# A table of tokens per expert tile from bf16 one-hot products with two column sets, joined on VectorE

## The chip, the core and the metric

The kernel runs on one core of a Trainium2 chip. The core has five engines that run their own instruction streams: TensorE (PE in the profile) for matrix products, VectorE (DVE), ScalarE (ACT), GpSimd (POOL) and SyncE (SP), whose queue issues most DMAs. They wait for each other on semaphores. The metric is the device time of one launch in microseconds, lower is better.

## The reference, cut to what matters

Four stages stand one after the other, each followed by a residual sum and a layer norm, on 4 x 1024 tokens of width 128: softmax attention, a switch layer with eight experts (each token goes to one), linear attention, and a second expert layer with two experts per token and two shared ones. The change lies in the first expert layer:

```python
logits = t @ switch_w + switch_b
route_prob = softmax(logits)
route_prob_max = max(route_prob, axis=-1)
routes = argmax(route_prob, axis=-1)
for e in range(8):
    h = gelu(t @ w1[e] + b1[e])
    y = h @ w2[e] + b2[e]
    out = where(routes == e, y, out)
out = out * route_prob_max[:, None]
```

## The kernel before

The 4096 tokens lie in 32 tiles of 128 (`TILES`, `P`). The kernel does not run every expert over every token. `route(0)` on DVE finds each token's expert, ranks the tokens of each expert, and gives each token a place in a sorted list in which every expert starts at a multiple of 128; 39 tiles of 128 places (`RTILES[0]`) are enough, and 40 (`LISTED`) are listed. `experts(0)` then works through the sorted tiles, one expert each: GpSimd fetches the 128 token rows of a tile from DRAM by an indirect DMA (`fetch`, L716), TensorE turns them (L1006), multiplies by the first weights (L1013) and the second (L1024), ScalarE applies the gelu (L1264), DVE copies the expert's weights (L1594), the turned rows (L1601) and adds the second bias (L1605), and GpSimd stores the rows to their tokens' places by another indirect DMA (`put`, L723). GpSimd issues eight fetches ahead (`XS_RING`) and then a store and a fetch in turn.

The indirect DMAs need a table: which token stands at place p of tile n. `fetch_at` holds the token number plus one (row 0 of the DRAM array is zero, for unused places), `put_at` the token number, or a dump row for unused places. The table is made from one-hot products. From each token's position, DVE takes the tile (`pos_tilef`) and the row in it (`pos_row`). `in_list` (L1543) is 1 where a token's tile equals the column, 128 partitions x 32 token tiles x 40 columns. `token_in` (L1547) is `in_list` times the token number plus one. `in_row` (L1551) is the one-hot of the row, 128 columns for each of 32 token tiles, made in four pieces (`ONE_HOTS`), each with its own step of the semaphore `row_step`. `list_tokens` on TensorE (L996) adds up 32 products, `in_row` of a token tile as weights and `token_in` of it as 40 moving columns, in fp32, in one PSUM bank. It waits for `token_in` and, every eight products, for the next piece of one-hots.

While TensorE works at that, DVE goes on in its own program order with the table of experts per tile (L1556 to L1563). Then it waits for the list (`listed`) and makes `fetch_at`, `unused`, `dump_at` and `put_at` from the PSUM bank (L1568 to L1573), each a step of `fetch_step`. GpSimd waits for step 1 before its first fetch and for step 4 before its first store. DVE then takes the sum and reciprocal for the gates (L1578, L1579) and enters `experts(0)`. Constants (`row_no`, `list_no`, `token_no`, `dump_no`) come from GpSimd's iotas (L694), long before. ScalarE, in its own order, takes the exponentials of the gates (L1277) and enters `experts(0)`.

Of the kernel before, what the change touches and what calls it, by code (L numbers as in the profile page):

```python
# [15 lines left out]
BF16 = mybir.dt.bfloat16  # L16
I32 = mybir.dt.int32
U32 = mybir.dt.uint32
ALU = mybir.AluOpType
ACT = mybir.ActivationFunctionType  # L20
AX = mybir.AxisListType

P = 128
BATCH, SEQ, D = 4, 1024, 128
TOKENS = BATCH * SEQ
TILES = TOKENS // P
# [22 lines left out]
DUMP = 2 * TOKENS  # L49
# [5 lines left out]
LISTED = RTILES[0] + 1  # L55
# [115 lines left out]
def program(nc, x, xT, wqT, wkT, wvT, woT, bq, bk, bv, bo, sw, swb, w1_0, w2_0, b2_0,  # L171
            wqkv, wout, rw, rb, w1_1, w2_1, b2_1, sw1, sw2, sb2, out, split_d, x1_d, xs_d, ys_d):
    with ExitStack() as ctx:
# [3 lines left out]
        def sem(name):  # L177
            return ctx.enter_context(nc.semaphore(name))
# [73 lines left out]
        def part(cols):  # L252
            taken[0] += cols
            assert taken[0] <= ARENA
            return arena[:, taken[0] - cols:taken[0]]
# [16 lines left out]
        token_no = listing[5][:, 0:TILES]  # L272
# [26 lines left out]
        in_list, token_in = (part(TILES * LISTED).rearrange("p (t n) -> p t n", t=TILES) for _ in range(2))  # L299
        in_row = v_all[:, :].rearrange("p (t n) -> p t n", t=TILES)  # L300
        unused, dump_at = part(LISTED), part(LISTED)
# [80 lines left out]
        x1_stored, numbered = sem("x1_stored"), sem("numbered")  # L382
        list_step, row_step, listed, fetch_step = (sem(n) for n in ("list_step", "row_step", "listed", "fetch_step"))
# [189 lines left out]
        def _(pool):  # L573
# [118 lines left out]
            for to, pattern, base, step in ((row_no, [[1, P]], 0, 0), (list_no, [[1, LISTED]], 0, 0),  # L692
                                            (token_no, [[P, TILES]], 1, 1), (dump_no, [[P, LISTED]], DUMP + 1, 1)):
                nc.gpsimd.iota(to, pattern, base=base, channel_multiplier=step, allow_small_or_imprecise_dtypes=True)\  # L694
                    .then_inc(numbered, 1)
# [14 lines left out]
            def fetch_experts():  # L710
# [17 lines left out]
                pool.wait_ge(fetch_step, 4)  # L728
# [23 lines left out]
            pool.wait_ge(fetch_step, 1)  # L752
# [37 lines left out]
        def _(pe):  # L790
# [198 lines left out]
            def list_tokens():  # L989

                for t in range(TILES):
                    if t == 0:
                        pe.wait_ge(list_step, 2)
                    if t % (TILES // ONE_HOTS) == 0:
                        pe.wait_ge(row_step, 1 + t // (TILES // ONE_HOTS))
                    last = mm(banks[2][:, 0:LISTED], in_row[:, t, :], token_in[:, t, :], start=t == 0, stop=t == TILES - 1)  # L996
                last.then_inc(listed, 1)
# [144 lines left out]
        def _(act):  # L1142
# [130 lines left out]
            def gate_exps(l):  # L1273

                act.wait_ge(route_step[l], EXP_STEP[l])
                exponent = (r_exp, r_exp1)[l]
                nc.scalar.activation(exponent, exponent, ACT.Exp).then_inc(gate_exp[l], 1)  # L1277

            mix(0)
            gate_exps(0)  # L1280
            experts(0)
# [55 lines left out]
        def _(dve):  # L1337
# [151 lines left out]
            def route(l):  # L1489
# [49 lines left out]
                if l == 0:  # L1539
                    step(ts(pos_tile, pos[0][:, :], 7, None, ALU.arith_shift_right))  # L1540
                    step(nc.vector.tensor_copy(pos_tilef, pos_tile))
                    dve.wait_ge(numbered, 4)
# [4 lines left out]
                    tt(token_in, in_list, token_no.unsqueeze(2).to_broadcast([P, TILES, LISTED]), ALU.mult)\  # L1547
# [18 lines left out]
                if l == 0:  # L1566
                    dve.wait_ge(listed, 1)
                    nc.vector.tensor_copy(fetch_at, banks[2][:, 0:LISTED]).then_inc(fetch_step, 1)  # L1568
                    ts(unused, banks[2][:, 0:LISTED], 0.5, None, ALU.is_lt).then_inc(fetch_step, 1)
                    dve.wait_ge(fetch_step, 2)  # L1570
                    tt(dump_at, unused, dump_no, ALU.mult).then_inc(fetch_step, 1)
                    dve.wait_ge(fetch_step, 3)
                    stt(put_at, banks[2][:, 0:LISTED], -1.0, dump_at, ALU.add, ALU.add).then_inc(fetch_step, 1)  # L1573
                    dve.wait_ge(fetch_step, 4)
# [216 lines left out]
```

## Time and profile before

| | us |
|---|---|
| median of 3 runs | 1461.62 (1459.88 to 1462.35) |
| profiled execution, its own time | 1461.68 |
| its span in the trace | 1459.1 |
| TensorE busy | 1247.4 |
| DVE busy | 1051.6 |
| ScalarE busy | 864.8 |
| GpSimd busy | 386.0 |

Times in the trace count from the span's start. The place of the change is the stretch from about 795 to 815 us. Busy shares say which engine works much over the whole program; what a short stretch is worth is read from the chain of waits and the order of time there.

### The profile page before, as it was taken

To read this page: it belongs to the slowest core of one execution; us is meant where nothing else is said; L and a number is where in the kernel's file an instruction comes from. 1 tells how busy PE (TensorE), PEld (TensorE's weight loads), DVE (VectorE), ACT (ScalarE), POOL (GpSimd) and SP (SyncE) were. 2 spreads that over 40 slices of the span, in tenths; PEclk is the share of its full clock that TensorE was granted. 3 is DMA by queue.
4 is the path that set the end of the run, shared out by engine and by line. 5 is a ranking of instruction groups with operands and counts; after the bars stand their busy time and mean duration, and the time that the engine had idled before them with its cause. 6 is when DMAs were issued, how large, how long until landed. Compare 5 with 4: busy or idle time off the path is not lost.

```text
span 1459.1 us, 29896 instructions
## 1 busy us (share of the span) xinstructions
PE 1247.4 (85%) x9568; PEld 636.7 (44%) x9569; DVE 1051.6 (72%) x1840; ACT 864.8 (59%) x1427; POOL 386.0 (26%) x435
## 2 busy tenths in 40 slices
PE   6279999999999999999985888289997988899990
PEld 4022222222222222223244887145556433699970
DVE  7589999999999999999736343669997411345548
ACT  5158888888888888888873244432224434455553
POOL 5100000000000000000220577156760077344443
PEclk9579999999999999999996799589998899999995
DMA  5300000000000000004152112500000011122223
GB/s 166 116 23 23 21 13 17 23 23 23 23 23 18 12 19 23 23 24 172 59 124 66 33 51 50 197 1 0 1 0 1 4 53 49 54 62 61 64 87 116
DMA packets 53023, 70.06 MB, mean 48 GB/s; under 512 B 8142, under 2 KB 41167, under 8 KB 52411
## 3 DMA queue, kind: packets, MB, share of 16 engines
q1 hardware_dynamic: 44010, 49.57, 10.3%
q0 software_dynamic: 8048, 18.83, 4.7%
q8 instruction: 71, 1.16, 0.3%
q10 hardware_dynamic: 864, 0.26, 0.1%
q14 instruction: 30, 0.24, 0.0%
HBM read 41.64 MB, written 26.68 MB: 47 GB/s over the span
## 4 chain that ended last, share of the span: by engine, by line
PE 56%; ACT 15%; issue 11%; DVE 7%; POOL 7%; DMA 2%; SPq 1%; ACTq 1%; DVEq 1%; POOLq 0%
PE sums L849 14%; ACT xa L1193 11%; PE pair L819 7%; PE pair L872 7%; PE pair L1013 5%; PE pair L1024 4%; PE pair L1072 4%; PE pair L1106 3%; PE pair L1098 3%; POOL arena L763 3%; DVE arena L1377 2%; POOL arena L716 2%; ACT o_rows L1147 1%; PE turn L833 1%; DVE arena L1645 1%
## 5 line engine op out<-in xcount | busy, mean ns | idle before, releaser
L1377 DVE TENSOR_REDUCE arena<-pair 128x2 f32<-128x1024 f32 x512 | 610.5, 1221 | 47.9 <-PE pair L819 34.7
L1193 ACT ACTIVATE xa<-pair 128x1024 f32<-128x1024 f32 x512 | 519.7, 1022 | 110.6 <-PE pair L872 101.4
L849 PE MATMUL sums<-xa,arena 128*32 128x256 f32 x4096 | 327.8, 392 | 11.8 <-ACT o_rows L1147 9.4
L819 PE MATMUL pair<-arena 48*128 48x512 bf16 x1024 | 203.4, 395 | 46.1 <-DMA arena<-split_parts 19.9
L1264 ACT ACTIVATE arena<-pair,arena 128x128 f32<-128x128 f32 x440 | 125.8, 368 | 156.6 <-PE pair L1013 153.0
L872 PE MATMUL pair<-arena 50*128 50x512 bf16 x1024 | 200.7, 389 | 2.2 <-DVE arena L1377 1.7
L849 PEld LDWEIGHTS sums<-xa,arena 128*32 128x32 f32 x4096 | 80.9, 108 | 155.7 <-issue 145.8
L1013 PE MATMUL pair<-arena 128*128 128x128 f32 x880 | 125.3, 287 | 22.0 <-DVE arena L1601 15.3
L636 POOL CAST arena<-arena 128x16 bf16<-128x16 f32 x32 | 6.3, 196 | 510.5 <-DVE arena L1385 510.5
L872 PEld LDWEIGHTS pair<-arena 50*128 50x128 bf16 x1024 | 49.1, 92 | 198.0 <-issue 114.0
L1013 PEld LDWEIGHTS pair<-arena 128*128 128x128 f32 x880 | 109.9, 196 | 33.1 <-DVE arena L1601 18.4
L1024 PE MATMUL pair<-w_s,arena 128*128 x880 | 117.3, 277 | 1.0 <-ACT arena L1264 1.0
L819 PEld LDWEIGHTS pair<-arena 48*128 48x128 bf16 x1024 | 49.6, 94 | 139.0 <-ACT xa L1193 91.7
L1024 PEld LDWEIGHTS pair<-w_s,arena 128*128 128x128 f32 x880 | 107.8, 193 | 1.3 <-issue 1.3
L740 POOL DMA_INDIRECT routed_outputs<-arena,home x71 | 68.4, 963 | 96.1 <-DVE arena L1605 93.7
L707 POOL DMA_INDIRECT sorted_rows<-xa,pos x64 | 61.3, 959 | 88.5 <-DVE arena L1556 68.8
L1594 DVE COPY arena<-w_s 128x516 f32 x112 | 50.0, 446 | 34.8 <-issue 26.4
L1072 PE MATMUL pair<-arena,upto 128*128 128x432 f32 (+1 forms) x192 | 69.0, 497 | 6.3 <-POOL arena L763 6.3
L1605 DVE TENSOR_TENSOR arena<-pair,b_s 128x128 f32<-128x128 f32 x110 | 31.9, 290 | 58.0 <-PE pair L1024 55.7
L763 POOL TENSOR_TENSOR arena<-arena,v_one 128x1152 f32<-128x1152 f32 x32 | 71.1, 2223 | 2.5
L1320 ACT ACTIVATE arena<-pair,sw_s 128x512 f32<-128x512 f32 x64 | 42.7, 687 | 48.8 <-PE pair L1098 48.8
L1098 PE MATMUL pair<-v_all,sw_s 128*128 128x512 f32 (+1 forms) x128 | 65.3, 614 | 0.8 <-DVE arena L1605 0.6
(225 smaller groups left out, 1383.3 us busy)
## 6 DMA issues: line engine op xcount, KB each, us to landing
arena<-split_parts SPq DMA_DIRECT2D x64, 96.0 KB
arena<-routed_outputs SPq DMA_DIRECT2D x24, 256.0 KB, 3.1
sorted_rows<-xb POOLq DMA_DIRECT2D x3, 1548.0 KB, 11.9
arena<-sorted_rows SPq DMA_DIRECT2D x72, 64.5 KB
w_s<-in_w SPq DMA_DIRECT2D x2, 2064.0 KB, 7.7
arena<-split_parts SPq DMA_DIRECT2D x64, 64.0 KB
w_s<-in_w SPq DMA_DIRECT2D x2, 2048.0 KB, 12.5
split_parts<-xa SPq DMA_DIRECT2D x8, 384.0 KB, 3.8
```

Source lines behind the costliest of these rows:

```text
L740: nc.gpsimd.indirect_dma_start(ys_d, bass.IndirectOffsetOnAxis(home[k % HOMES][:, 0:1].bitcast(U32), 0), ys[k % TILE_SET], None).then_inc( ...
L763: nc.gpsimd.tensor_tensor(kv[r].rearrange("p (h i j) -> p h i j", h=HEADS, i=HD), phi[r][:, D:2 * D].rearrange("p (h i) -> p h i", h=HEADS ...
L819: last = mm(pairs[pair][:, u, :], q_rows[r][at, t, m * P:(m + 1) * P], k_rows[r][at, t, half * BLOCK:(half + 1) * BLOCK], start=True, stop ...
L849: last = mm(sums_bank[VPAD * h:VPAD * (h + 1), cols], v_quad[r][:, kt, h, :], probs[:, (2 * a + t) % 4, u, cols], start=kt == 0 and part = ...
L872: last = mm(pairs[score_pair(first, s)][:, u, :], k_rows[r][at, t, kt * P:(kt + 1) * P], q_rows[r][at, t, half * BLOCK:(half + 1) * BLOCK] ...
L1013: last = mm(banks[2 + p][:, f * P:(f + 1) * P], w1_now[p][:, f * P:(f + 1) * P], xsT[p], start=True, stop=True)
L1024: last = mm(banks[4 + p][:, 0:D], hT[p][:, f * P:(f + 1) * P], w2_s[:, bass.ds(e * (FC * D) + f * D, D)], start=f == 0, stop=f == FC - 1)
L1072: last = mm(banks[3 * stream + k][:, 0:(h1 - h0) * HV], sums[:, :], kv[n % 4][:, h0 * HV:h1 * HV], start=begin, stop=True, skip_group_chec ...
L1098: mm(banks[u % 4], sw1_s[:, s, f * P:(f + 1) * P], xT_all[:, bass.ds(g * BLOCK, BLOCK)], start=True, stop=True).then_inc(sh_made.sem, 1)
L1193: nc.scalar.activation(probs[:, (2 * a + t) % 4, :, :].rearrange("p u n -> p (u n)"), pairs[score_pair(first, 2 * a + t)][:, :, :].rearran ...
L1264: last = nc.scalar.activation(hT[p][:, f * P:(f + 1) * P], banks[2 + p][:, f * P:(f + 1) * P], gelu, bias=w1_now[p][:, FF + f:FF + f + 1])
L1377: nc.vector.tensor_reduce(half_max[r][:, m, 2 * t:2 * t + 2, half:half + 1], pairs[pair][:, :, :], AX.X, ALU.max, negate=True)\
```

## The change

The token number t x 128 + p + 1 is no longer summed as one fp32 column set. The moving columns become two sets of 40 in bf16: one holds the token tile's number plus one (`tile_no`), the other the place in the tile, which is the partition (`token_p`, one column). Both are small integers. The first set is made by DVE as before, the second by ScalarE from `in_list` with a per-partition scale. `in_row` is written as bf16 too. TensorE's 32 products then have bf16 operands and 80 columns. Behind the list DVE joins the two sums: 128 x the tile part + 1 - 128 + the place, at least 0 for the fetch. So the tail has seven instructions where it had four, the fetch waits for step 3 and the first store for step 7. TensorE also waits for the new semaphore `token_step`, and GpSimd makes one more constant. The core of the diff:

```diff
-        token_no = listing[5][:, 0:TILES]
+        tile_no = listing[5][:, 0:TILES]
+        token_p = listing[5][:, TILES:TILES + 1]
...
-        in_list, token_in = (part(TILES * LISTED).rearrange("p (t n) -> p t n", t=TILES) for _ in range(2))
-        in_row = v_all[:, :].rearrange("p (t n) -> p t n", t=TILES)
-        unused, dump_at = part(LISTED), part(LISTED)
+        in_list = part(TILES * LISTED).rearrange("p (t n) -> p t n", t=TILES)
+        token_in = part(TILES * LISTED).bitcast(BF16).rearrange("p (t s n) -> p t s n", t=TILES, s=2)
+        in_row = v_all[:, 0:TOKENS // 2].bitcast(BF16).rearrange("p (t n) -> p t n", t=TILES)
+        token_up, unused, dump_at = part(LISTED), part(LISTED), part(LISTED)
...
-                                            (token_no, [[P, TILES]], 1, 1), (dump_no, [[P, LISTED]], DUMP + 1, 1)):
+                                            (tile_no, [[1, TILES]], 1, 0), (token_p, [[0, 1]], 0, 1),
+                                            (dump_no, [[P, LISTED]], DUMP + 1, 1)):
...
-                pool.wait_ge(fetch_step, 4)
+                pool.wait_ge(fetch_step, 7)
...
-            pool.wait_ge(fetch_step, 1)
+            pool.wait_ge(fetch_step, 3)
...
                         pe.wait_ge(list_step, 2)
+                        pe.wait_ge(token_step, 1)
...
-                    last = mm(banks[2][:, 0:LISTED], in_row[:, t, :], token_in[:, t, :], start=t == 0, stop=t == TILES - 1)
+                    last = mm(banks[2][:, 0:2 * LISTED], in_row[:, t, :], token_in[:, t, :, :].rearrange("p s n -> p (s n)"),
+                              start=t == 0, stop=t == TILES - 1)
...
             gate_exps(0)
+            act.wait_ge(numbered, 5)
+            act.wait_ge(list_step, 1)
+            nc.scalar.activation(token_in[:, :, 1, :], in_list, ACT.Copy, scale=token_p).then_inc(token_step, 1)
...
-                    tt(token_in, in_list, token_no.unsqueeze(2).to_broadcast([P, TILES, LISTED]), ALU.mult)\
+                    tt(token_in[:, :, 0, :], in_list, tile_no.unsqueeze(2).to_broadcast([P, TILES, LISTED]), ALU.mult)\
...
-                    nc.vector.tensor_copy(fetch_at, banks[2][:, 0:LISTED]).then_inc(fetch_step, 1)
-                    ts(unused, banks[2][:, 0:LISTED], 0.5, None, ALU.is_lt).then_inc(fetch_step, 1)
+                    tile_part, row_part = banks[2][:, 0:LISTED], banks[2][:, LISTED:2 * LISTED]
+                    ts(token_up, tile_part, float(P), 1.0 - P, ALU.mult, ALU.add).then_inc(fetch_step, 1)
+                    dve.wait_ge(fetch_step, 1)
+                    tt(token_up, token_up, row_part, ALU.add).then_inc(fetch_step, 1)
                     dve.wait_ge(fetch_step, 2)
+                    ts(fetch_at, token_up, 0.0, None, ALU.max).then_inc(fetch_step, 1)
+                    ts(unused, token_up, 0.5, None, ALU.is_lt).then_inc(fetch_step, 1)
+                    dve.wait_ge(fetch_step, 4)
                     tt(dump_at, unused, dump_no, ALU.mult).then_inc(fetch_step, 1)
-                    dve.wait_ge(fetch_step, 3)
-                    stt(put_at, banks[2][:, 0:LISTED], -1.0, dump_at, ALU.add, ALU.add).then_inc(fetch_step, 1)
-                    dve.wait_ge(fetch_step, 4)
+                    ts(token_up, token_up, 0.0, None, ALU.max).then_inc(fetch_step, 1)
+                    dve.wait_ge(fetch_step, 6)
+                    stt(put_at, token_up, -1.0, dump_at, ALU.add, ALU.add).then_inc(fetch_step, 1)
+                    dve.wait_ge(fetch_step, 7)
```

On ScalarE the row of instructions between the exponentials of the gates and the first gelu of the experts reads so before (each kernel has its own line numbers, the names are the memories written and read):

```order
L1147 ACTIVATE arena<-pair 128x512
L1277 ACT_TABLE_LOAD
L1277 ACTIVATE arena<-arena 128x256
L1264 ACT_TABLE_LOAD
L1264 ACTIVATE arena<-pair,arena 128x128 x4
```

and so with the change:

```order
L1153 ACTIVATE arena<-pair 128x512
L1283 ACT_TABLE_LOAD
L1283 ACTIVATE arena<-arena 128x256
L1289 ACTIVATE arena<-arena,max_store 128x32x40
L1270 ACT_TABLE_LOAD
L1270 ACTIVATE arena<-pair,arena 128x128 x4
```

The new instruction (L1289) stands ahead of the gelu's table load, which now follows it.

On DVE the end of the expert table, the tail behind the list and the gates stand so before (`arena` holds the small routing memories, `max_store` the constants, `fetch_at` and `put_at`, `pair` the PSUM bank):

```order
L1563 SCALAR_TENSOR_TENSOR tile_expert<-arena 1x40
L1568 CAST max_store<-pair 128x40
L1569 TENSOR_SCALAR arena<-pair 128x40
L1571 TENSOR_TENSOR arena<-arena,max_store 128x40
L1573 SCALAR_TENSOR_TENSOR max_store<-pair,arena 128x40
L1578 TENSOR_REDUCE arena<-arena 128x32
L1579 RECIPROCAL gate<-arena 128x32
```

and so with the change:

```order
L1572 SCALAR_TENSOR_TENSOR tile_expert<-arena 1x40
L1578 TENSOR_SCALAR arena<-pair 128x40
L1580 TENSOR_TENSOR arena<-arena,pair 128x40
L1582 TENSOR_SCALAR max_store<-arena 128x40
L1583 TENSOR_SCALAR arena<-arena 128x40
L1585 TENSOR_TENSOR arena<-arena,max_store 128x40
L1586 TENSOR_SCALAR arena<-arena 128x40
L1588 SCALAR_TENSOR_TENSOR max_store<-arena 128x40
L1593 TENSOR_REDUCE arena<-arena 128x32
L1594 RECIPROCAL gate<-arena 128x32
```

The write of `fetch_at` (`max_store`) is the first instruction of the tail before (L1568) and the third now (L1582), and three more stand in the tail.

## Rows read from the trace of the kernel before

**Rows 1.** Page: the span of the profiled execution.

```profile
span 1459.1 us, 29896 instructions
```

**Rows 2.** Chain of waits, 770 to 950 us: start us, us, what.

```profile
799.78 13.86 PE pair L996 x64
...
916.22 0.30 DVE arena L1605
...
917.32 0.96 POOL routed_outputs L723
```

**Rows 3.** Order of time, GpSimd: start, us, operation, count, [idle before, releaser]; below, each line's durations (ns).

```profile
827.92 1.00 POOL L723 DMA_INDIRECT routed_outputs<-arena,max_store  x1 [0.30 <-issue]
...
830.50 1.00 POOL L723 DMA_INDIRECT routed_outputs<-arena,max_store  x1 [0.30 <-issue]
...
L716 POOL DMA_INDIRECT arena<-normed_rows,max_store x40: 940/968/1107, 814.8 to 907.2; - x40
...
L723 POOL DMA_INDIRECT routed_outputs<-arena,max_store x39: 964/989/1074, 825.2 to 917.3; - x39
```

**Rows 4.** Order of time, 795 to 819 us; last, line L1551 as in rows 3.

```profile
795.38 1.49 DVE L1543 TENSOR_TENSOR arena<-max_store,arena 128x1280 f32<-128x1280 f32 x1
...
798.42 4.62 DVE L1551 TENSOR_TENSOR v_all<-max_store,arena 128x1024 f32<-128x1024 f32 x4
...
799.78 13.85 PE L996 MATMUL pair<-arena,v_all 128*128 128x40 f32 x64 [11.02 <-DVE v_all L1551]
...
804.72 0.19 DVE L1563 SCALAR_TENSOR_TENSOR tile_expert<-arena 1x40 int32<-1x40 f32 x1
813.74 0.20 DVE L1568 CAST max_store<-pair 128x40 int32<-128x40 f32 x1 [8.83 <-PE pair L996]
...
814.08 0.20 DVE L1571 TENSOR_TENSOR arena<-arena,max_store 128x40 f32<-128x40 f32 x1
814.31 0.20 DVE L1573 SCALAR_TENSOR_TENSOR max_store<-pair,arena 128x40 int32<-128x40 f32 x1
...
814.82 1.04 POOL L716 DMA_INDIRECT arena<-normed_rows,max_store  x1 [53.04 <-DVE max_store L1573]
...
818.09 0.29 DVE L1601 COPY arena<-pair 128x128 f32<-128x128 f32 x1 [1.16 <-PE pair L1006]
...
L1551 DVE TENSOR_TENSOR v_all<-max_store,arena x4: 1217/1218/1219, 798.4 to 801.8; 128x1024 f32<-128x1024 f32 x4
```

**Rows 5.** Lines L996 and L962: duration ns min/median/max, first and last start; L962's stretch.

```profile
L996 PE MATMUL pair<-arena,v_all x64: 403/414/416, 799.8 to 813.2; 128*128 128x40 f32 x64
...
L962 PE MATMUL pair<-router_w,arena x8: 361/361/380, 782.2 to 783.7; 128*128 128x8 f32 x8
...
782.18 1.87 PE L962 MATMUL pair<-router_w,arena 128*128 128x8 f32 x8 [0.69 <-ACT arena L1147]
```

**Rows 6.** Stretches: us, busy of PE PEld DVE ACT POOL, granted clock, DMA share, GB/s.

```profile
799.70:813.70 14.00, 13.85 (x64) 13.73 (x64) 5.04 (x9) 0.00 (x0) 0.00 (x0) 0.50 0.00 0
...
820.00:822.00 2.00, 1.54 (x8) 1.14 (x8) 0.30 (x2) 1.14 (x4) 1.70 (x2) 0.50 0.22 66
822.00:824.00 2.00, 2.00 (x18) 2.00 (x18) 0.71 (x2) 1.05 (x4) 1.39 (x3) 0.94 0.12 33
```

**Rows 7.** ScalarE: order of time, and one line's group on the page.

```profile
778.03 0.60 ACT L1147 ACTIVATE arena<-pair 128x512 f32<-128x512 f32 x1 [0.56 <-PE pair L924]
778.52 1.25 ACT L1227 ACTIVATE xa<-arena,shift,rstd 128x128 f32<-128x128 f32 x3
...
787.50 1.28 ACT L1264 ACT_TABLE_LOAD   x1
820.55 1.14 ACT L1264 ACTIVATE arena<-pair,arena 128x128 f32<-128x128 f32 x4 [31.77 <-PE pair L1013]
...
L1193 ACT ACTIVATE xa<-pair 128x1024 f32<-128x1024 f32 x512 | 519.7, 1022 | 110.6 <-PE pair L872 101.4
```

**Rows 8.** Order of time, SyncE's queue: the last store of normed rows.

```profile
779.80 0.36 SPq L522 DMA_DIRECT2D normed_rows<-xa  x1
```

More of the change, by code:

```diff
@@ L382, in program @@
         x1_stored, numbered = sem("x1_stored"), sem("numbered")
+        token_step = sem("token_step")
         list_step, row_step, listed, fetch_step = (sem(n) for n in ("list_step", "row_step", "listed", "fetch_step"))
@@ L1541, in route @@
                     step(nc.vector.tensor_copy(pos_tilef, pos_tile))
-                    dve.wait_ge(numbered, 4)
+                    dve.wait_ge(numbered, 5)
                     tt(in_list, list_no.unsqueeze(1).to_broadcast([P, TILES, LISTED]),
```

## The prediction

> **What bounds the kernel now.** I read the page first, for the span of 1459.1 us [rows 1]. The busy shares there are means over the whole program and do not help, because the change touches one short place. So I followed the chain of waits through that place [rows 2]. From 799.78 to 813.63 us the chain is one line, L996: 32 products that list the tokens of each expert tile, recorded as 64. Ahead of it stands the DVE work that makes its operands, behind it a short DVE tail, then GpSimd's first indirect fetch at 814.82 [rows 4]. After that GpSimd issues one indirect DMA after the other: 0.97 to 0.99 us each at the median and 0.30 between, so a pair (one store, one fetch) takes 830.50 - 827.92 = 2.58 us [rows 3]. 79 of them (40 and 39) fill the time from 814.82 to the end of the last at 917.32 + 0.96 = 918.28 almost without a gap, and what follows starts when they end [rows 2, 3]. So the whole rest of the program hangs on the first fetch: what the listing gives, the end of the program gets.
>
> Then the order of time in the listing [rows 4]. The reader should see three things. DVE makes the one-hots in four pieces (798.42 to 803.04), and TensorE starts on the first at 799.78. TensorE needs 13.85 us for work that DVE delivers in 4.62, so TensorE is the bound. DVE goes on with the expert table, starts the table's last instruction (L1563) at 804.72, and then sits idle for 8.83 us until TensorE is done. With DVE's own work as it is, that idle time is all this change can win.
>
> **The products.** A run of n products costs (n - 1) starts plus one duration. For L996: (13.85 - 0.414) / 63 = 0.213 us from start to start. The router's products, with 8 columns instead of 40, give (1.87 - 0.361) / 7 = 0.216 [rows 5]. Both stand at a granted clock of 0.50, which is the 1.2 GHz level [rows 6]. The number of columns makes no difference, so the load of 128 weight columns sets the pace: it runs beside the product before it. A change from 40 to 80 columns is then free as long as the columns take less time than the weights.
>
> What one bf16 product costs is shown by no row of this shape. Upper end: not cheaper than one fp32 record, 0.213, but one record per product, 32 instead of 64. Lower end: half of it, 0.107, if one record of fp32 carries two passes over the weights and bf16 one. I take 0.107: before, each product stands as two records, and the rows of 8 and 40 columns say that weights alone are paid for. Then eight products take 8 x 0.107 = 0.86 us, less than the 1.15 us of one piece of one-hots (4.62 / 4), and TensorE waits for DVE. The last piece is there at 803.04. TensorE started 0.14 us after the first piece (798.42 + 1.218 = 799.64 against 799.78), so it ends at 803.04 + 0.14 + 7 x 0.107 + 0.414 = 804.34, and DVE saw the end of the list 0.11 us late (813.63 against 813.74): 804.45. DVE itself is free only at 804.72 + 0.23 = 804.95 (0.23 is its step from one dependent instruction to the next, 814.08 to 814.31) [rows 4]. So DVE's table is next late, with 0.5 us to spare, and the tail begins at 804.95 instead of 813.74: **-8.79 us**. At the upper end TensorE sets the pace: 799.78 + 31 x 0.213 + 0.414 + 0.11 = 806.9, which is 2.0 us later: -6.8. The two ends differ so little because the DVE cover begins at 0.150 us per product ((804.95 - 799.78 - 0.52) / 31).
>
> One rule of the Trainium skill speaks against 0.107. "TensorE: Matmul & The Clock Gate", Part 3, The mechanism, says that a weight load overlaps matmuls in flight only when they use other row groups; here all use all 128 rows. By that rule of the Trainium skill weights and columns would add up, an estimate of (128 + 80) / 1.2 = 173 ns per product, the list would be seen done at 805.7, and the program would take 1454.1. This trace does not agree: 8 and 40 columns, which by the rule would differ by two times 32 columns in each record (53 ns), cost 0.216 and 0.213 [rows 5].
>
> **Operands.** DVE's products for the list keep their number and size: one of 1280 elements for the tile number, as long as the mask of that size, 1.49 us, and four of 1024 into bf16. Their inputs stay fp32, so I leave them at 1.49 and 1.218; bounds are below, as a rival. The second column set is made by ScalarE from the same mask: 1280 elements. ScalarE's rows give 0.60 us for 512 and 1.022 for 1024 elements, 0.82 ns each, so 1.23 for 1280, and about 0.13 more for a per-partition scale (three instructions with such operands take 1.25, 0.42 each, where 0.60 - 384 x 0.82 ns = 0.28 is left for 128 elements without) [rows 7]. It starts when the mask is done at 796.87 and ends at about 798.3. TensorE cannot start before the first one-hots at 799.64, so 1.3 us of DVE work hide it; without that cover it would cost up to 1.4. ScalarE has nothing else to do: it is idle from 788.78 to 820.55 [rows 7]. The order shows that the table load for the expert stage (1.28 us) moves behind this instruction, from 787.50 to about 798.3; its first user comes 12 us later even if that moves up by 8.3. The fifth iota on GpSimd lies at 761 us, where the engine then waits for 53 us.
>
> **The tail.** Before, the first of four instructions released the fetch. Now it is the third of seven, and the second and third wait for the one ahead: 2 x 0.23 = **+0.46 us**. If the fetch waited for all of the tail, it would be three steps more, +0.69. What GpSimd needs after its release stays: 814.82 - 813.94 = 0.88, much as at the end of the stage, where it starts 0.80 after the DVE row at 916.22 ends [rows 2, 3]. Behind the longer tail on DVE stand the sum and the reciprocal of the gates and the first staging copy, up to 0.69 later, where TensorE's first transposition, which waits for the fetch's landing, is 0.46 later. DVE then waits 1.16 us for that transposition (L1601) [rows 4], so 0.23 of it is used up and nothing more. The stores' wait goes to the seventh step; the first store comes 10 us later.
>
> **Sum.** -8.79 + 0.46 = -8.33. The profiled execution took 1461.68 (span 1459.1 and 2.58 around it), the median of the timed runs is 1461.62, so the two bases agree. 1461.68 - 8.33 = 1453.35, rounded 1453.4. The layer-1 call of the router has no list and is not touched.
>
> **Rivals.**
> *The products are no cheaper each* (0.213): worked out above, -6.8 + 0.46, so 1455.3. For it: no bf16 row with 128 full weight columns and few matmul columns stands in the trace. Against: the two records.
> *TensorE's clock comes later in the expert stage.* It was still 0.50 from 820 to 822 us, after the stage had begun near 817.6, and 0.94 from 822 to 824 [rows 6]. At 0.50 a tile costs about 1.9 us up, 1.9 down (7 x 0.213 + 0.42) and 0.4 for the transposition (one record alone, 0.361 to 0.414 [rows 5]), 4.2 in all, against GpSimd's 2.58: each further tile at half clock costs 1.6. One or two: 1455.0 to 1456.6.
> *Slower than before* is the same mechanism carried on: from the sixth further tile (8.33 / 1.6 = 5.2) the gain is gone, and with all 39 tiles at half clock the time would be about 1453.4 + 62 = 1516. For it: TensorE has half as many records ahead of the stage. Against it: the 13.85 us of records left the clock at 0.50 all along, and the stage still stood at 0.50 from 820 to 822, so it now begins from the same level [rows 6]. The Trainium skill ("TensorE: Matmul & The Clock Gate", Part 1) says that the throttled state is the default and activity releases it; by that rule the list itself would have come to full clock, and the shorter list would be a loss for the stage. These rows do not agree for this list.
> *bf16 output makes DVE faster.* If the one-hots and the mask product took half (4 x 0.61 + 0.75 = 3.2 us less), TensorE would set the pace: start 798.4, done by 798.4 + 31 x 0.107 + 0.52 = 802.2, 2.7 us more gain: 1450.7. Against: their inputs are still fp32, and the rows of 1024 and 1280 elements differ by 0.27 us, 1.07 ns an element, as for fp32.
> *The gain does not arrive*, because the first fetch waits for something else, or a later stage has its own anchor: 1461.6. Against: the last store of the normed rows is issued at 779.80 [rows 8], 25 us before the tail, and GpSimd's issues fill the stage.
>
> **How the numbers follow.** Forecast 0.77; products at 0.213: 0.06; later clock by one or two tiles: 0.07; faster DVE: 0.04; gain lost: 0.04; slower: 0.02. 0.2% of 1461.6 is 2.9 us, about what a measurement of this kernel can tell; the first four cases lie below 1458.7, so faster 0.94, same 0.04, slower 0.02. The range: the runs before spread from 1459.88 to 1462.35, so 2 us below the forecast, 1451.4; above it the products at 0.213 and most of the clock rival, 1456.4.
>
> **What would show it.** Right: 32 records of the list, in four groups with waits for DVE's one-hots, the last ending near 804.3; no wait of DVE for the list; the tail's first row at about 804.95; the first fetch near 806.5; the same distance of some 103.5 us to GpSimd's last store. Wrong: a DVE wait behind the expert table (products dearer than 0.150), a list that starts late behind ScalarE, or a distance from first fetch to last store that has grown.

## The result, and the profile after

The changed kernel takes 1450.68 us at the median of four runs (1449.58 to 1451.84), the kernel before 1461.31 in the runs beside it (1459.88 to 1462.35): a ratio of 0.9927, with a 95% interval of 0.9915 to 0.9939. Faster was right. The forecast of 1453.4 was 2.7 us too slow, and the time lies 0.7 us below the low end of the range, 1451.4. The profiled execution took 1450.07.

The page of the kernel after, span and busy time of the engines (share of the span, instructions):

```profile
span 1448.3 us, 29838 instructions
PE 1234.6 (85%) x9536; PEld 623.0 (43%) x9537; DVE 1051.1 (73%) x1843; ACT 865.3 (60%) x1428; POOL 385.9 (27%) x436
```

Now the order of time in the listing of the kernel after; it answers to [rows 2 to 4]. The columns are start, us, engine, line, operation, out<-in, count, and in brackets the idle time before and who ended it:

```profile
794.48 1.49 DVE L1552 TENSOR_TENSOR arena<-max_store,arena 128x1280 f32<-128x1280 f32 x1
...
796.07 1.37 ACT L1289 ACTIVATE arena<-arena,max_store 128x1280 bf16<-128x1280 f32 x1 [9.49 <-DVE arena L1552]
796.11 1.49 DVE L1556 TENSOR_TENSOR arena<-arena,max_store 128x1280 bf16<-128x1280 f32 x1
...
797.52 4.62 DVE L1560 TENSOR_TENSOR v_all<-max_store,arena 128x1024 bf16<-128x1024 f32 x4
...
798.88 0.69 PE L1001 MATMUL pair<-arena,v_all 128*128 128x80 bf16 x8 [11.02 <-DVE v_all L1560]
...
799.93 0.71 PE L1001 MATMUL pair<-arena,v_all 128*128 128x80 bf16 x8 [0.35 <-DVE v_all L1560]
...
801.07 0.72 PE L1001 MATMUL pair<-arena,v_all 128*128 128x80 bf16 x8 [0.42 <-DVE v_all L1560]
...
802.20 0.53 PEld L1001 LDWEIGHTS pair<-arena,v_all 128*128 128x128 bf16 x8 [0.60 <-DVE v_all L1560]
802.20 0.72 PE L1001 MATMUL pair<-arena,v_all 128*128 128x80 bf16 x8 [0.42 <-DVE v_all L1560]
...
803.83 0.19 DVE L1572 SCALAR_TENSOR_TENSOR tile_expert<-arena 1x40 int32<-1x40 f32 x1
804.05 0.20 DVE L1578 TENSOR_SCALAR arena<-pair 128x40 f32<-128x40 f32 x1
...
804.51 0.18 DVE L1582 TENSOR_SCALAR max_store<-arena 128x40 int32<-128x40 f32 x1
...
805.57 1.05 POOL L720 DMA_INDIRECT arena<-normed_rows,max_store  x1 [44.97 <-DVE max_store L1588]
...
808.88 0.29 DVE L1616 COPY arena<-pair 128x128 f32<-128x128 f32 x1 [1.11 <-PE pair L1012]
...
816.57 1.00 POOL L727 DMA_INDIRECT routed_outputs<-arena,max_store  x1 [1.18 <-PE pair L1012]
...
907.57 0.97 POOL L727 DMA_INDIRECT routed_outputs<-arena,max_store  x1 [0.30 <-issue]
```

TensorE's one run of 13.85 us [rows 4] has become four groups of eight, each waiting for a piece of DVE's one-hots (L1560). The last group ends at 802.92. DVE comes out of its own table at 803.83 and starts the tail (L1578) with no idle time in brackets, where it stood 8.83 us before. So the bound has passed from TensorE to DVE's table. GpSimd's first fetch follows 0.88 us after L1582 ends (804.69 to 805.57).

The source line L1001 of the kernel after: duration in ns as minimum/median/maximum, first and last start, forms.

```profile
L1001 PEld LDWEIGHTS pair<-arena,v_all x32: 103/144/146, 798.9 to 802.6; 128*128 128x128 bf16 x32
L1001 PE MATMUL pair<-arena,v_all x32: 226/268/269, 798.9 to 802.6; 128*128 128x80 bf16 x32
```

There are 32 records, one per product. Within a group one starts (0.72 - 0.268) / 7 = 0.065 us after the other, against 0.213 for each of the 64 before.

Where did the time go? I cut each execution at two events: the start of the mask (`in_list`, the DVE row of 128x1280 elements) and the first fetch. The next table is worked out from the same rows in every trace. The third column begins at the first record of the last group of outer-product sums in linear attention (`upto`, six records) and ends at the first rank product of the second router: linear attention's output projection and the second router's scores lie between. It is called the late stretch below; the expectations count it from an event 1.7 us later (56.6 and 54.4 us there).

| kernel, execution | mask to first fetch | first fetch to span's end | sums to second router's ranks |
|---|---|---|---|
| before | 814.82 - 795.38 = 19.44 | 1459.1 - 814.82 = 644.3 | 1154.61 - 1096.32 = 58.29 |
| before, again | 19.44 | 644.6 | 58.33 |
| after | 805.57 - 794.48 = 11.09 | 1448.3 - 805.57 = 642.7 | 1143.56 - 1087.49 = 56.07 |
| after, again | 11.10 | 642.9 | 56.08 |

The listing gave 8.35 us, where 8.33 were forecast. But the program behind the first fetch, which the change does not touch, is 1.6 us shorter too. The rest of the difference between the profiled executions (1461.68 - 1450.07 = 11.6) does not belong to the change: the mask started 0.9 earlier, a time that lay between 793.2 and 796.4 in all the traces here, whatever the kernel, and 0.8 lies outside the span. Over all timed runs the means are 1461.3 (27 runs of before, beside the first four experiments) and 1451.1 (9 of after): 10.2, near 8.35 + 1.6. The intervals of the ratios, here and in the first experiment, allow 8.3 to 12.4 us, so the 1.6 rest on the traces more than on the times. So the experiments had two questions. Is the 8.35 due to what the prediction says? Where do the 1.6 us come from?

### The profile page after: what moved, and what is told of

Its sections match the earlier page's. It is cut to its first block, busy times and chain, and to the rows that moved or that the text cites. A ratio compares the mean times of both kernels' runs of the same rounds, so it can differ in the third digit from the quotient of the medians.

```text
span 1448.3 us, 29838 instructions
## 1 busy us (share of the span) xinstructions
PE 1234.6 (85%) x9536; PEld 623.0 (43%) x9537; DVE 1051.1 (73%) x1843; ACT 865.3 (60%) x1428; POOL 385.9 (27%) x436
## 3 DMA queue, kind: packets, MB, share of 16 engines
q8 instruction: 71, 1.16, 0.3%
## 4 chain that ended last, share of the span: by engine, by line
PE 55%; ACT 16%; issue 11%; DVE 7%; POOL 7%; DMA 1%; SPq 1%; ACTq 1%; DVEq 1%; POOLq 0%
PE sums L853 14%; ACT xa L1199 11%; PE pair L823 8%; PE pair L876 7%; PE pair L1019 6%; PE pair L1030 4%; PE pair L1078 4%; PE pair L1112 3%; PE pair L1104 3%; POOL arena L767 3%; DVE arena L1386 2%; POOL arena L720 2%; ACT o_rows L1153 1%; PE turn L837 1%; POOL routed_outputs L727 1%
```

## The experiments

**The two kernels again**, unchanged, for a second trace of each.

> The kernel before, unchanged, as a control. Ratio 1 within its interval. Theory A: its trace shows 19.4 us from mask to first fetch, as before, but the length before the mask (795.4 us) or behind the first outer product (503.3 us) differs by 0.5 us or more, with another granted clock in the projection stretch (0.70 and 0.73 for some 12 us in the first trace). Theory B: those lengths come back within 0.3 us, with the same clocks.

> The changed kernel once more, unchanged. In the first pair of traces the listing (start of the mask on DVE to the first fetch) gave 8.35 us (19.44 to 11.09), as forecast, but the span shrank by 10.8: 0.9 us before the listing, 0.5 in the expert stage and 1.1 net behind it, with a granted clock of 1.00 in the second attention's projection stretch where the kernel before had 0.70 and 0.73. Theory A: only the listing's 8.35 us belong to the change; the other 2.4 are stretches in which the clock or the attention fall out differently from run to run. Then this trace has 11.1 us from mask to first fetch again, but other lengths than 790.4 us before the mask (by 0.5 us or more) or than 502.1 us from the first outer product to the end, and the median over more rounds comes nearer to 8.3 below before: 1451.5 to 1453.5. Theory B: the change also shortens the rest for good, by 2 us. Then the same lengths come back within 0.3 us, and the median stays at 1450.5 to 1451.

Measured: 1461.04 (11 runs, ratio 1.0001, 0.9992 to 1.001) and 1451.8 (5 runs, 0.9929, 0.9916 to 0.9943). The second and fourth lines of the table are theirs. Each theory was right in part: the median of 1451.8 and the moved start of the mask (796.17 instead of 794.48) are as theory A had them, but the lengths behind the first fetch came back within 0.3 us, as theory B had them. So the 1.6 us stand between both pairs of traces, and they are not a matter of the mask's start: before_again began its mask earlier (793.57) than after_again (796.17).

**The changed kernel with the gain taken back.** DVE does idle work between the expert table and the tail: five in-place maxima over an unused part of `v_all`, 8.49 us.

```diff
+                    spare = v_all[:, TOKENS // 2:TOKENS // 2 + 1450]
+                    for n in range(5):
+                        tt(spare, spare, spare, ALU.max).then_inc(held, 1)
+                        dve.wait_ge(held, 1 + n)
                     dve.wait_ge(listed, 1)
```

> The changed kernel with five idle VectorE instructions of 1450 elements (about 1.67 us each, 8.4 us in all) between the expert table and the tail, so that the first fetch comes as late as before. Theory A: what the listing gives is the whole gain, one for one: 1460.0 to 1462, ratio 0.999 to 1.001. Theory B: the rest of the gain stays: about 1459, ratio 0.9985.

Measured: 1461.32 (11 runs, ratio 0.9995, 0.9986 to 1.0004). Mask to fetch is 19.62, first fetch to span's end 644.7, the late stretch 58.72. With the fetch put back to its old place, the extra 1.6 us vanish as well. So they do not come from the new instructions as such (the second column set, ScalarE's table load, GpSimd's iota); in these five traces they go with the length of the listing. The next two experiments show that the length of the listing does not decide it alone.

**Two column sets, but in fp32.**

```diff
-        token_in = part(TILES * LISTED).bitcast(BF16).rearrange("p (t s n) -> p t s n", t=TILES, s=2)
-        in_row = v_all[:, 0:TOKENS // 2].bitcast(BF16).rearrange("p (t n) -> p t n", t=TILES)
+        token_in = part(2 * TILES * LISTED).rearrange("p (t s n) -> p t s n", t=TILES, s=2)
+        in_row = v_all[:, :].rearrange("p (t n) -> p t n", t=TILES)
```

> The two column sets and the join alone: token columns and one-hots stay fp32, 80 columns. If the load of the 128 weight columns sets the pace of an fp32 record (0.213 us at 8 and at 40 columns), the list stays 13.85 us long with 64 records, DVE waits for it as before, and the only cost is the longer tail: +0.46 us, 1461.8. If weights and columns add up, 64 records get dearer by two times 40 columns at 1.2 GHz, 0.067 us each: +4.3, 1465.6. Either way no gain: it is the type, not the split, that gives it.

Measured: 1461.91 (11 runs, ratio 1.0003, 0.9994 to 1.0012): no gain. The order of time of this kernel, TensorE's run and DVE's first tail row, then its line L1001 in two fences:

```profile
800.20 13.91 PE L1001 MATMUL pair<-arena,v_all 128*128 128x80 f32 x64 [11.02 <-DVE v_all L1560]
...
814.22 0.20 DVE L1578 TENSOR_SCALAR arena<-pair 128x40 f32<-128x40 f32 x1 [8.89 <-PE pair L1001]
```

```profile
L1001 PE MATMUL pair<-arena,v_all x64: 421/421/472, 800.2 to 813.7; 128*128 128x80 f32 x64
```

Again two records per product and (13.91 - 0.421) / 63 = 0.214 us from start to start, at 80 columns, as at 40 (0.213) and 8 (0.216) [rows 5]. The type alone makes the gain; the second column set costs TensorE nothing in fp32. The 8.89 us in brackets are DVE's old idle time. This kernel's listing is as long as before (19.96), and from the first fetch to the span's end it takes 644.05, yet its late stretch was short (56.11). It lost the time in the expert stage, which took 103.59 from first fetch to last store, against 102.50 before: the granted clock was still 0.50 from 822 to 824 and 0.56 from 824 to 826, 8 to 10 us after the first fetch.

**Three doses of the idle work**, 1.6, 2.4 and 3.4 us longer from mask to fetch than the changed kernel (12.71, 13.50 and 14.51 against 11.09), by one operation of 1354 columns, two of 970, two of 1455.

> The changed kernel with one idle VectorE instruction (1354 elements, about 1.6 us) ahead of the tail. Over nine timed runs the changed kernel is 10.2 us below before, where its listing gives 8.35. Seen so far from the last outer product's projection to the second router's rank products: 56.6, 56.6 and 57.0 us in the traces with a listing of 19.4 to 19.6 us (before, twice, and the held one), 54.4 in those with 11.1 (changed, twice) and 20.0 (two sets in fp32). The long ones have a fall of the granted clock to 0.50 for about 7 us in the second projection stretch. Theory A (chance from run to run): one for one, 1451.2 + 1.6 = 1452.8. Theory C: where the later stages fall against the changes of TensorE's clock is set by the length of the listing, and this length brings the fall back: that stretch is 56.6 to 57.0 long again and the time is 1454.0 to 1455.

> Two idle instructions of 970 elements, about 2.4 us. Theory A: 1453.6. Theory C: the fall of the clock need not be there at this length; if the stretch is 54.4 the time is at or below that of the run held by 1.6, although the listing is 0.8 longer: 1453 to 1454.5.

> Two idle instructions of 1455 elements, about 3.4 us. Theory A: 1454.6. Theory C: 54.4 in that stretch as without any hold, so the whole 3.4 us show and nothing more: 1454.6, about what the run held by 1.6 takes.

Measured medians, six runs each: 1454.1 (ratio 0.9941, 0.9927 to 0.9956), 1454.21 (0.9951, 0.9939 to 0.9963), 1453.38 (0.995, 0.9937 to 0.9962). The longest hold is not the slowest kernel. The runs of the first fall into two groups, 1450.2 and 1451.23 against 1453.91 to 1454.72. The means are 1453.1, 1454.0 and 1454.0, so 2.0, 2.9 and 2.9 above the changed kernel's 1451.1 for doses of 1.6, 2.4 and 3.4. This is too coarse to tell a straight line from steps. The traces say more: the first fetch to the span's end took 643.83, 643.82 and 643.34, between the changed kernel and the kernel before, and the late stretch 57.94, 56.41 and 56.30. The first and the third began their fetches within 0.11 us of each other (807.97 and 807.86), and their late stretches still differ by 1.6, so the time at which the rest starts does not decide it either. In the first of them the time was not lost where I had expected it, at the projection, but behind it: the granted clock stayed down from 1122.54 to 1136.18, against 1121.44 to 1131.68 in the kernel after.

**A listing made shorter still**: GpSimd makes the tile numbers' column set in DVE's place, and the last four instructions of the expert table go behind the tail.

```diff
+            pool.wait_ge(list_step, 1)
+            nc.gpsimd.tensor_tensor(token_in[:, :, 0, :], in_list, tile_no.unsqueeze(2).to_broadcast([P, TILES, LISTED]), ALU.mult)\
+                .then_inc(list_step, 1)
...
-                    tt(token_in[:, :, 0, :], in_list, tile_no.unsqueeze(2).to_broadcast([P, TILES, LISTED]), ALU.mult)\
-                        .then_inc(list_step, 1)
```

> The changed kernel with VectorE relieved: GpSimd, idle there, makes the tile column set from the mask, and the last four instructions of the expert table go behind the tail. VectorE's one-hots start 1.5 us earlier and 0.9 us of table leave the way of the tail, so the first fetch comes 2.0 to 2.4 us earlier after the mask (8.7 to 9.1 instead of 11.1), unless GpSimd's instruction (128x1280; 2.2 us for 1152 elements elsewhere) ends late or slows VectorE. One for one: 1449.0. By theory C the clock may give or take up to 2 us of it.

Measured: 1451.04 (6 runs, ratio 0.9928, 0.9916 to 0.9939), and mask to fetch 10.94, only 0.15 less than after. The order of time of this kernel shows why:

```profile
797.47 6.76 DVE L1561 TENSOR_TENSOR v_all<-max_store,arena 128x1024 bf16<-128x1024 f32 x4
797.49 3.40 POOL L757 TENSOR_TENSOR arena<-arena,max_store 128x1280 bf16<-128x1280 f32 x1 [32.93 <-DVE arena L1556]
```

The four one-hots take 6.76 us on DVE instead of 4.62 while GpSimd's 3.40 us lie beside them (the longest of the four 3.35 us, the others 1.21 to 1.22): 2.1 us of what was won were lost again. The Trainium skill, "SBUF — State Buffer", section "Who interferes with whom", says that a VectorE instruction with two SBUF inputs contends with a GpSimd instruction that reads SBUF. This trace agrees: both instructions are of that kind, and DVE's is 2.14 us longer than in the kernel after.

**The late stretch filled, in both kernels.** What happens there is seen in the granted clock. The stretches of before are (us, then busy time and records of PE, PEld, DVE, ACT and POOL, then the granted clock, DMA share and GB/s):

```profile
1104.00:1112.00 8.00, 5.39 (x41) 5.07 (x40) 5.73 (x27) 4.80 (x10) 0.00 (x0) 0.90 0.01 2
1112.00:1119.00 7.00, 7.00 (x38) 7.00 (x36) 3.32 (x21) 4.21 (x11) 0.00 (x0) 0.53 0.00 0
1119.00:1127.00 8.00, 7.28 (x59) 6.71 (x59) 6.69 (x33) 5.44 (x15) 0.00 (x0) 0.99 0.00 0
```

The same view of before_again:

```profile
1110.60:1117.60 7.00, 7.00 (x37) 7.00 (x36) 3.35 (x20) 4.33 (x11) 0.00 (x0) 0.52 0.00 0
```

and of the kernel after, the same place in the program:

```profile
1095.20:1103.20 8.00, 5.75 (x41) 5.56 (x41) 5.91 (x29) 4.49 (x9) 0.00 (x0) 0.85 0.02 4
1103.20:1110.20 7.00, 6.27 (x52) 5.71 (x52) 5.59 (x32) 4.88 (x13) 0.00 (x0) 1.00 0.00 0
1110.20:1118.20 8.00, 7.28 (x60) 6.66 (x58) 5.83 (x29) 6.45 (x17) 0.00 (x0) 1.00 0.00 0
```

Before, the clock falls to its lower level, 1.2 GHz, for some 7 us around 1112 to 1119; TensorE is busy all through them and gets 38 records done, where after has 52 in the same time at 2.4 GHz. Ahead of the fall TensorE had been busy for 5.39 of 8 us, in after for 5.75 of 8 at that place, with no fall behind it. The longest gap ahead of it is a wait of TensorE for DVE:

```profile
1102.37 1.94 PE L924 MATMUL pair<-ident,mixed 128*128 128x128 f32 x8 [3.95 <-DVE mixed L1691]
```

The same gap stands in after (3.96 us), so it does not by itself bring the fall. The experiment puts four products whose result nobody reads into that gap:

```diff
+            pe.wait_ge(qkv_read.sem, qkv_read.done(TILES - 1))
+            for n in range(4):
+                mm(banks[6], ident[:, :], xT_all[:, n * BLOCK:(n + 1) * BLOCK], start=True, stop=True)
             pe.wait_ge(cum_read.sem, cum_read.done(TILES - 1))
             mix(1)
```

> The kernel before with four more fp32 products of 512 columns on TensorE (some 3.5 us, result unused) in the idle 4 us between the linear attention's last sums and the second projection, so that the granted clock does not fall there. Seen so far: from the first fetch to the end 644.3 and 644.6 us in the traces of before, 642.7 and 643.0 in those of the changed kernel; the second projection stretch (last outer product's projection to the second router's rank products) 56.6 against 54.4, with 7 us of clock 0.50 more in it. Theory C (the rest of the gain, 1.6 us, is where the clock's falls come): without the idle time that stretch no longer differs, 52 to 54.5 us in both filled kernels, and the time falls by 2 to 4 to 1457.5 to 1459.5. Theory A (chance): the stretch changes by less than 1 us, no gain.

> The changed kernel with the same four products in the same idle time. Theory C: it gains less by them than the kernel before, as it did not have the longer fall: the same stretch as the filled kernel before within 0.5 us, and a difference between the two filled kernels of 8.35 plus at most 1 instead of 10.2, so 1449 to 1451. Theory A: no change, 1451.1, and still 10 below.

Measured: before_filled 1459.06 (12 runs, ratio to before 0.9983, 0.9973 to 0.9992), after_filled 1451.67 (5 runs, 0.9933, 0.9921 to 0.9946). The order of time and the stretch in before_filled:

```profile
1100.00 3.60 PE L1093 MATMUL sums<-v_all,ident 128*128 128x512 f32 x8
1104.12 1.07 PE L924 MATMUL pair<-ident,mixed 128*128 128x128 f32 x8 [0.52 <-DVE mixed L1694]
```

```profile
1113.00:1120.00 7.00, 6.64 (x48) 6.34 (x47) 4.67 (x24) 4.82 (x12) 0.00 (x0) 0.85 0.00 0
```

The wait is down from 3.95 to 0.52 and the stretch takes 56.15 instead of 58.29; in after_filled it is 56.14, as without filling (56.07). The time at the lower clock got shorter, but it is not gone: the 0.85 in this window are some 2 us at 0.50 (1113 to 1115). Added up over the late stretch in windows of 1 us, TensorE stood at the lower clock for 20.5 us in before, 13.7 in before_filled, and 13.7 and 13.6 in after and after_filled. So in this stretch the fill gives before the 2.1 us that stood between it and after, and gives after nothing.

In whole times before gained 2.3 by the means (1461.04 in the 17 runs beside it, 1458.75 filled), and the median of 1459.06 lies where theory C had put it. The two filled kernels differ by 1458.75 - 1451.49 = 7.3, against 10.2 without filling and 8.35 to 9.35 expected; after_filled is 0.7 above the range of its expectation. By their intervals the two ratios are uncertain by 1.4 and 1.8 us, so the missing 1 us is not clear of scatter. The trace of before_filled does not show the gain at its end: from the first fetch to the span's end it takes 644.63, as before. Its expert stage and linear attention's sums, which stand ahead of the fill with the code of before, took 2.1 us longer than there. The profiled execution was one of its longer ones (1460.9; the twelve lie between 1456.4 and 1460.9). So the fill's effect on the late stretch is shown, and its way into the whole time rests on the timed runs.

**A candidate for the best**: after_filled with the last four table instructions behind the tail.

> As the last, and the last four instructions of the expert table on VectorE go behind the tail; GpSimd makes nothing (its product held VectorE up by 2.1 us in the run called shorter). The list is done at about the end of the table's second instruction, so the first fetch comes 0.9 us earlier after the mask, 10.2 instead of 11.1; VectorE then has 0.2 us to spare at the first staging. One for one 0.9 us below the filled changed kernel.

Measured: 1451.06 (5 runs, ratio 0.993, 0.9917 to 0.9943). Mask to fetch went from 11.09 to 10.21, as expected. In the whole time it is 0.6 less than after_filled and 0.4 more than the first four runs of the changed kernel, both inside their scatter. No version here is clearly better than the changed kernel.

## Why the prediction was right in its listing and wrong behind it

**What bounds the listing, right.** TensorE's list was the bound, DVE's table is next late. From the mask to the tail's first row it was 813.74 - 795.38 = 18.36 us and is 804.05 - 794.48 = 9.57: -8.79, the forecast's first term to the digit. That this is due to the type is shown by two_sets_fp32.

**The cost of a product, too high, without effect.** I took 0.107 us with that as the lower bound; 0.065 was measured. The weight loads alone stand (0.53 - 0.144) / 7 = 0.055 apart, half of 0.107. As the products stand further apart than their loads, the load does not set the pace in bf16 as it does in fp32, and 80 columns need not be free there. What I left out is that bf16 may halve the load itself beside halving the passes. The Trainium skill, "TensorE: Matmul & The Clock Gate", section "Weight-path perf modes — Fast Weight Load (FWL) and DoubleRow", says that 128 columns of weights that are not fp32 load about twice as fast, as measured on trn2. These rows agree if one fp32 record carries two passes over the weights, as the prediction supposed (0.213 / 2 = 0.107 against 0.055); no run shows the two passes by themselves. The list ended at 802.92 instead of the forecast's 803.44 (804.34 in the prediction; this execution's mask started 0.90 earlier), and DVE's table hid the difference, as the prediction's cover said it would.

**The rule that was weighed against it.** Weight loads and columns of full-row products do overlap: fp32 records of 8, 40 and 80 columns stand 0.216, 0.213 and 0.214 us apart. By the rule of the Trainium skill told in the prediction ("TensorE: Matmul & The Clock Gate", Part 3) they would add up, and 40 further columns would cost an estimate of 0.067 us a record (two times 40 columns at 1.2 GHz, as expected ahead of two_sets_fp32). These runs do not agree with it.

**Operands and tail, right.** ScalarE's column set took 1.37 us (forecast 1.36) and was done at 797.44, ahead of the first one-hots. DVE's products stayed at 1.49 and 4.62 with bf16 output, so that rival is out; that the 1450.7 it stood for is what was measured is a coincidence. The tail cost +0.44 for +0.46: 18.36 + 0.20 + 0.88 before, 9.57 + 0.64 + 0.88 now. The first staging copy waits 1.11 us for its transposition (1.16 before).

**TensorE's clock in the expert stage: mildly as the rival had it.** Stretches of the kernel after, columns as above, to set beside [rows 6]:

```profile
799.70:804.00 4.30, 2.15 (x24) 1.59 (x24) 4.13 (x9) 0.00 (x0) 0.00 (x0) 0.50 0.00 0
808.00:814.00 6.00, 4.76 (x19) 4.10 (x20) 1.43 (x4) 1.14 (x4) 4.58 (x5) 0.50 0.21 55
814.00:816.00 2.00, 2.00 (x19) 2.00 (x18) 0.87 (x3) 1.14 (x4) 1.08 (x2) 0.94 0.16 33
```

The list runs at 0.50 as before, and the stage starts at 0.50 and rises near 814, 8.4 us after the first fetch (before near 822, 7.2 after). GpSimd's first store waits 1.18 us for TensorE (0.58 before). But its queue takes that back: from the first fetch to the start of the last store it is 907.57 - 805.57 = 102.00, against 917.32 - 814.82 = 102.50, and 102.52 against 102.78 in the second traces. The prediction had named the right distance to look at (103.5, to the store's end), and it did not grow.

**The step that failed.** "So the whole rest of the program hangs on the first fetch: what the listing gives, the end of the program gets." The rest does hang on the first fetch: when after_held put the fetch back, the end went back with it. But the rest does not have a fixed length, and the sum had put its change at nothing. Behind the fetch it took 644.3 and 644.6 us before and 642.7 and 642.9 after. Its parts in us, from rows of each trace (the last column is the part of the late stretch in which TensorE stood at the lower clock, added up from windows of 1 us):

| execution | first fetch to last store | on to the last sums | late stretch | on to the span's end | all | late, at the lower clock |
|---|---|---|---|---|---|---|
| before | 102.50 | 179.00 | 58.29 | 304.49 | 644.28 | 20.5 |
| before_again | 102.78 | 178.99 | 58.33 | 304.49 | 644.59 | 20.5 |
| after | 102.00 | 179.92 | 56.07 | 304.74 | 642.73 | 13.7 |
| after_again | 102.52 | 180.05 | 56.08 | 304.28 | 642.93 | 13.6 |
| after_held | 101.51 | 179.71 | 58.72 | 304.77 | 644.71 | 20.5 |
| two_sets_fp32 | 103.59 | 179.87 | 56.11 | 304.48 | 644.05 | 13.6 |
| held_16 | 101.34 | 179.64 | 57.94 | 304.91 | 643.83 | 17.0 |
| before_filled | 103.36 | 180.24 | 56.15 | 304.88 | 644.63 | 13.7 |
| after_filled | 102.43 | 180.24 | 56.14 | 304.55 | 643.36 | 13.6 |

Between the first two kernels the late stretch lost 2.2 us, with TensorE at the lower clock in it for 6.8 us less; linear attention gave 0.8 of that back (GpSimd's products there, 32 records of 128x1152 elements, start from 956.6 to 1092.7 before and from 947.0 to 1083.9 after). The expert stages differ by 0.4 us on average between the two kernels, less than the two executions of after among themselves (0.52). That the late stretch's length follows its time at the lower clock holds in every row, after_held brings the long fall back, and filling the gap shortens it in before without any shift.

What stays open is which execution gets the long fall, and so how much of the 1.6 us is the change's own. Neither the length of the listing (two_sets_fp32 has the long one and no long fall) nor the time of the first fetch (held_16 and held_34) decides it alone. A short late stretch does not make a short rest either: two_sets_fp32 and before_filled lost in the expert stage and linear attention most or all of what they won there, and in before_filled these stand ahead of the edit, so single traces of the same code differ by up to 2.1 us in them. I can't say from the three doses what a further shift would bring.

The range's low end missed for the same reason: it held 2 us of scatter between runs, and nothing for a rest that gets shorter. Of the 2.7 us by which the forecast was too slow, some 1.9 are this by the means (10.2 - 8.35; 1.6 in the traces); 0.4 are the base (1461.68 in one execution, 1461.3 in the mean), and 0.4 scatter, as the mean of all nine runs is 1451.1. That the time fell just outside the range and not just inside is in part this scatter.

## What to carry to other kernels

Small integers and one-hots that go through TensorE in fp32 pay for two records of 128 weight columns per product; in bf16 there was one, at under a third of the time each, and a second column set was a cheap way to keep the numbers exact. What such a change can win is the idle time of the engine that waits for the list (8.83 us here), not the time that TensorE saves (11 us of records). Where everything behind an edit moves by some microseconds and the trace shows the clock falling in later stages, put about 2 us on both sides of the range, as a fall more or less was worth 2.2 us here. Look for the gaps ahead of those falls: filling one took 2.1 us out of the stretch behind it in the kernel that had the long fall, and nothing in the one that had not.

## What the runs showed of the hardware that was not expected

- The same stretch of the program, some 300 us behind the change, took 58.3 to 58.7 us with 20.5 us at the lower clock in it (before, before_again, after_held) and 56.1 with 13.7 (after, after_again, two_sets_fp32). Closing a TensorE gap of 3.95 us to 0.52 ahead of it (before_filled: 56.15) brought the short form without a shift. What decides between the two is not shown.
- bf16 weight loads of 128 columns stood 0.055 us apart at the lower clock, fp32 records 0.213: with two records per fp32 product, 0.43 against 0.065 per product, a factor of 6.6.
- An elementwise product of 1280 elements took 3.40 us on GpSimd beside DVE's one-hots, where DVE takes 1.49 for one of that size, and DVE's two-input instructions took 2.14 us longer meanwhile.
